# Second attention: row scores five heads ahead, outputs in three banks and scaled behind the last maxima

**Trace summary.** How to read it: one execution, slowest core, us unless ns; L and a number is a source line. 1 busy time by engine, 2 the same in 40 slices (tenths; PEclk the granted TensorE clock), 3 DMA queues, 4 the chain that set the end, 5 groups by cost and what they waited for, 6 DMA issues and landing times. The chain is left out here.

```text
span 256.4 us, 4228 instructions; the slowest of 8 cores (250.0 to 256.4 us)
## 1 busy us (share of the span) xinstructions
PE 212.7 (83%) x1613; PEld 150.1 (59%) x1613; DVE 181.3 (71%) x383; ACT 95.0 (37%) x152; POOL 35.9 (14%) x37
## 2 busy tenths in 40 slices
PE   8489999994007999999899977998969566999993
PEld 2279999964003656556465633565646342788882
DVE  3569999997787999999996566776674654243342
ACT  2326000131113553535565312345756562233230
POOL 2310000000002000000000002324854561000000
PEclk9979999999556999999999999999985957799999
DMA  6655941000635000000000000045000000000001
GB/s 133 199 135 177 223 135 56 0 3 0 71 89 205 4 3 1 0 3 0 0 1 3 0 5 4 20 116 143 5 3 0 6 1 0 3 0 3 0 3 41
DMA packets 17291, 11.49 MB, mean 45 GB/s; under 512 B 9571, under 2 KB 14835, under 8 KB 17267
## 3 DMA queue, kind: packets, MB, share of 16 engines
q1 hardware_dynamic: 12566, 10.63, 15.3%
q10 hardware_dynamic: 4704, 0.58, 1.4%
HBM read 9.81 MB, written 1.38 MB: 44 GB/s over the span
## 5 line engine op out<-in xcount | busy, mean ns | idle before, releaser
L993 PE MATMUL banks<-row_memory,w_hi 128*128 128x256 f16 (+1 forms) x264 | 56.7, 325 | 0.0
L259 PE MATMUL banks<-w_hi 128*128 128x512 f16 x75 | 25.3, 475 | 22.1 <-PEq L896 17.9
L1019 PE MATMUL banks<-w_hi,arena 128*128 128x256 f16 x192 | 35.1, 273 | 1.4 <-DVE arena L1070 1.3
L993 PEld LDWEIGHTS banks<-row_memory,w_hi 128*128 128x128 f16 x264 | 26.3, 100 | 14.1 <-ACT row_memory L946 0.9
L993 PE MATMUL banks<-row_memory,w_lo 128*128 128x256 f16 (+1 forms) x132 | 32.1, 325 | 0.0
L1070 DVE TENSOR_TENSOR arena<-arena 128x512 f16<-128x512 f32 x24 | 16.5, 688 | 22.0 <-ACT arena L960 22.0
L259 PEld LDWEIGHTS banks<-w_hi 128*128 128x128 f16 x75 | 8.1, 115 | 33.1 <-issue 29.0
L953 ACT ACTIVATE arena<-banks,c_ge 128x512 f32<-128x512 f32 x24 | 16.3, 681 | 28.4 <-PE banks L993 28.4
L396 ACT ACTIVATE w_hi<-wf 128x1024 f16<-128x1024 f32 x12 | 12.7, 1057 | 34.1 <-DVE wf L377 24.4
L654 PE MATMUL banks<-arena,con 128*128 128x128 f32 x208 | 25.0, 275 | 0.0
L654 PEld LDWEIGHTS banks<-arena,con 128*128 128x128 f32 x208 | 24.0, 192 | 0.0
(11 more groups left out here) (169 smaller groups left out, 336.6 us busy)
## 6 DMA issues: line engine op xcount, KB each, us to landing
arena<-in_b_qkv_t SPq DMA_DIRECT2D x1, 1280.0 KB, 6.0
arena<-in_gate_scale_t SPq DMA_DIRECT2D x4, 256.0 KB
arena<-in_up_scale_t SPq DMA_DIRECT2D x4, 256.0 KB
arena<-in_down_scale_t SPq DMA_DIRECT2D x4, 256.0 KB
row_memory<-in_x SPq DMA_DIRECT2D x4, 128.0 KB, 3.4
con<-in_consts SPq DMA_DIRECT2D x1, 512.0 KB, 16.4
row_memory<-in_x_rows SPq DMA_DIRECT2D x1, 512.0 KB, 15.7
xna<-scratch SPq DMA_DIRECT2D x4, 128.0 KB
```

What stands on the lines that cost most here:

```text
L259: nc.tensor.matmul(o, w_hi[0][:, F - P:F], w_hi[0][:, F - ROWS:F], start=True, stop=True)
L993: ins = nc.tensor.matmul(o[:, g * rows:(g + 1) * rows][:, cols], w[:, c:c + P], xx[:, kt, cols], start=n == 0, stop=n == 3 * KT - 1)
L1019: ins = nc.tensor.matmul(down_tile(j), v[i % R][:, g * rows + j * P:g * rows + (j + 1) * P], w[:, c:c + D], start=False, stop=end and v is ...
```

**Starting point.**

- median of 3 runs: 258.93 us
- profiled execution, its time: 258.35 us
- its span on the slowest core: 256.4 us
- spans of the 8 cores: 250.0 to 256.4 us
- TensorE matmul busy: 212.7 us (83%)
- VectorE busy: 181.3 us (71%)
- ScalarE busy: 95.0 us (37%)
- GpSimd busy: 35.9 us (14%)
- mean granted TensorE clock of that core: 0.919

**Task.**

```python
x = x + _L0_attn_a_ref(_layernorm(x), ...)
x = x + _L0_ffn_ref(_layernorm(x), ...)
x = x + _L0_attn_b_ref(_layernorm(x), w_qkv, b_qkv)
x = x + _L0_ffn_ref(_layernorm(x), ...)
...
# _L0_attn_b_ref: B, S, D = 4, 512, 256; 16 heads of 16
q = q * cos + _rotate_half(q) * sin
k = k * cos + _rotate_half(k) * sin
scores = jnp.einsum('bhqd,bhkd->bhqk', q, k) / norm
scores = jnp.where(causal, scores, mask_value)
attn = jax.nn.softmax(scores, axis=-1)
out = jnp.einsum('bhqk,bhkd->bhqd', attn, v)
```

**Patch.** Output rows of heads are collected in chunks of six (6, 6, 4) in three banks (6, 7 and 3) and no longer in chunks of four in two banks, so no bank is used twice. VectorE scales the first two chunks after the maxima of all heads. Row scores run five heads ahead. Within a step the order is now always column scores, row scores, output rows. The filling matmuls ahead of and within the steps, the order of the first heads, the place of the low part of the values on GpSimd and of the turned maxima on ScalarE are changed as well.

```diff
-CHUNK = 4
+CHUNK = 6
...
-        FILLED = {2: 4, 4: 2}
-        LEAD = 4
+        AHEAD = 5
+        PAIRED = 4
...
         def score_base(n):
-            return ring * (n % 2) if n < LEAD else 0
+            return ring * (n % 2) if n < PAIRED else 0
 
         def out_bank(c):
-            return bank(6 + c % 2)[:, 0:QT * CHUNK * OW].rearrange("p (j n c) -> p j n c", j=QT, c=OW)
+            return bank((6, 7, 3)[c])[:, 0:QT * CHUNK * OW].rearrange("p (j n c) -> p j n c", j=QT, c=OW)
...  GpSimd
-                        if n == 1:
+                        if n == 2:
                             pool.wait_ge(s["b_vhi_ready"], 1)
                             nc.gpsimd.tensor_tensor(va[:, :, :, HD:2 * HD], vf, va[:, :, :, 0:HD], ALU.subtract
                                                     ).then_inc(s["b_vlo_ready"], 1)
...  ScalarE
                     probabilities(1)
+                    probabilities_hi(1)
                     act.wait_ge(s["b_v_out"], 1)
                     act.wait_ge(s["b_heads_set"], 1)
                     nc.scalar.copy(va[:, :, :, 0:HD], vf).then_inc(s["b_vhi_ready"], 1)
-                    probabilities_hi(1)
-                    max_hi(2)
-                    for n in range(2, steps):
-                        if n < NH:
-                            probabilities(n)
-                            if n % 2 and (n + 1) // 2 + 1 < NH // 2:
-                                max_hi((n + 1) // 2 + 1)
-                            probabilities_hi(n)
+                    for n in range(2, NH):
+                        if n % 2 == 0 and n // 2 + 1 < NH // 2:
+                            max_hi(n // 2 + 1)
+                        probabilities(n)
+                        probabilities_hi(n)
...  TensorE
-                            if n >= 1 and (n >= LEAD or n % 2 == 0 or n == 3):
-
-                                pe.wait_ge(s["b_max_taken"], QT * (n - 1 if n >= LEAD else n - 2) + k + 1)
+                            if n >= 2:
+
+                                pe.wait_ge(s["b_max_taken"], QT * (n - 1 if n > PAIRED else n - 2) + k + 1)
...
-                        if n % CHUNK == 0 and n >= 2 * CHUNK:
-                            pe.wait_ge(s["b_o_read"], n // CHUNK - 1)
...
                     row_scores(2)
                     row_scores(3)
                     pe.wait_ge(s["b_rope_sum"], 6)
-                    for j in range(2):
-                        project_values(j)
+                    project_values(0)
+                    project_values(1)
+                    row_scores(4)
                     pe.wait_ge(s["b_rope_sum"], 8)
                     column_scores(0)
-                    for j in range(2, RT):
-                        project_values(j)
+                    project_values(2)
                     max_turn(1)
                     column_scores(1)
-                    for n in range(steps):
-                        if n == 0:
-                            keep_clock(bank(3), 2)
-                        if n in FILLED:
-                            keep_clock(bank(3), FILLED[n])
-                        elif n % 2 == 0 and n < NH:
+                    row_scores(5)
+                    project_values(3)
+                    row_scores(6)
+                    keep_clock(bank(3), 3)
+                    max_turn(2)
+                    keep_clock(bank(3), 4)
+                    column_scores(2)
+                    row_scores(7)
+                    column_scores(3)
+                    row_scores(8)
+                    values(0)
+                    values(1)
+                    for n in range(4, steps):
+                        if n % 2 == 0 and n < NH - 2:
                             keep_clock(bank(3), 1)
-                        if n % 2 == 0 and 2 <= n and n // 2 + 1 < NH // 2:
+                        if n % 2 == 0 and n // 2 + 1 < NH // 2:
                             max_turn(n // 2 + 1)
-
-                        if n % 2 and n + LEAD < NH:
-                            row_scores(n + LEAD)
-                        if 2 <= n < NH:
+                        if n < NH:
                             column_scores(n)
-                        if n % 2 == 0 and n + LEAD < NH:
-                            row_scores(n + LEAD)
-                        if 0 <= n - 2 < NH:
-                            values(n - 2)
+                        if n + AHEAD < NH:
+                            row_scores(n + AHEAD)
+                        values(n - 2)
...  VectorE
                     def rows_out(c):
 
-                        dve.wait_ge(s["b_av_done"], CHUNK * (c + 1))
-                        T = out_bank(c)
-                        link(nc.vector.reciprocal(rec[:], T[:, :, :, 2 * HD]))
-                        both = T[:, :, :, 0:2 * HD].rearrange("p j n (x c) -> p (j n) c x", x=2)
-                        nc.vector.tensor_reduce(osc[:].rearrange("p j n c -> p (j n) c"), both, AX.X, ALU.add
-                                                ).then_inc(s["b_o_read"], 1)
-                        dve.wait_ge(s["b_o_read"], c + 1)
...
+                        size = min(CHUNK, NH - c * CHUNK)
+                        dve.wait_ge(s["b_av_done"], c * CHUNK + size)
+                        T = out_bank(c)[:, :, 0:size]
+                        r, o = rec[:, :, 0:size], osc[:, :, 0:size]
+                        link(nc.vector.reciprocal(r, T[:, :, :, 2 * HD]))
+                        for j in range(QT):
+                            ins = nc.vector.tensor_reduce(o[:, j], T[:, j, :, 0:2 * HD].rearrange(
+                                "p n (x c) -> p n c x", x=2), AX.X, ALU.add)
+                        link(ins)
...
                     maxima(2)
                     maxima(3)
+                    maxima(4)
                     values_out(range(2))
                     max_lo(1)
+                    maxima(5)
                     values_out(range(2, RT))
-                    for n in range(steps):
-                        if n + LEAD < NH:
-                            maxima(n + LEAD)
-                            if n % 2 and (n + 1) // 2 + 1 < NH // 2:
-                                max_lo((n + 1) // 2 + 1)
-                        if n in (CHUNK + 2, 2 * CHUNK + 2):
-                            rows_out(n // CHUNK - 1)
-                    rows_out(2)
+                    maxima(6)
+                    for n in range(2, NH - 2):
+                        if n % 2 == 0:
+                            max_lo(n // 2 + 1)
+                        if n + AHEAD < NH:
+                            maxima(n + AHEAD)
+                    rows_out(0)
+                    rows_out(1)
                     for n in range(NH - SHARED, NH):
...
-                    rows_out(3)
+                    rows_out(2)
```

More of the change, by code:

```diff
@@ L107 @@
 b_max_in0 b_max_in1 b_kq_ready b_exp_ready b_phi_ready b_plo_ready b_plo_shared b_av_done
-exp_table_asked b_pads_set b_o_read
+exp_table_asked b_pads_set
 """.split()
@@ L1548, in rows_out @@
                     def rows_out(c):
-                        dve.wait_ge(s["b_av_done"], CHUNK * (c + 1))
-                        T = out_bank(c)
-                        link(nc.vector.reciprocal(rec[:], T[:, :, :, 2 * HD]))
-                        both = T[:, :, :, 0:2 * HD].rearrange("p j n (x c) -> p (j n) c x", x=2)
-                        nc.vector.tensor_reduce(osc[:].rearrange("p j n c -> p (j n) c"), both, AX.X, ALU.add
-                                                ).then_inc(s["b_o_read"], 1)
-                        dve.wait_ge(s["b_o_read"], c + 1)
[L1557 to L1560, removed]
+                        size = min(CHUNK, NH - c * CHUNK)
[7 more added lines that the diff above has]
+                        link(ins)
+                        link(nc.vector.tensor_tensor(o, o, r.unsqueeze(3).broadcast_to([P, QT, size, HD]), ALU.mult))
+                        xo = X[:, 0:QT, c * CHUNK * HD:(c * CHUNK + size) * HD].rearrange("p j (n c) -> p j n c", c=HD)
+                        link(nc.vector.tensor_tensor(xo, xo, o, ALU.add))
                     maxima(0)
```

**Outcome.** Run time went down by 3.0%.

The changed kernel takes 251.54 us (median of 5 runs, 250.53 to 251.69) against 259.41 us for the kernel before in the same comparison. The ratio is 0.9697, with a 95% interval of 0.9656 to 0.9738: 3.0% faster, about 7.9 us. In five executions (286.19 and 261.39 us of the kernel before, 274.65 us with the odd steps turned, 280.23 and 255.09 us with both parts put back) one die, four of the chip's eight cores, ran longer at a lower clock than the other; the ratios leave them out, the medians do not.

What follows compares the result with a forecast made beforehand. TensorE was taken to set the pace of the second attention, whose savings reach the end one for one. The terms -3.3 - 1.5 + 0.5 + 0.8 = -3.5 us gave 255.5 us, range 252.8 to 259.5 us.

Steps and rivals of the forecast that it cites:

- the pace of the undisturbed heads: Second attention, heads 2 to 7: 1.90 us a head, the base against which 2.73 us up to head 11 was counted.
- The stall of the first chunk: Heads 7 to 11: transpose of maxima waits 1.93 us for VectorE's scaling; removing wait and half clock saves 3.3 us.
- The half clock behind it: Clock at 0.50 for 192 to 196 us behind the first chunk's wait; should mostly go, within the 3.3 us.
- The second chunk: At 200 to 204 us: an equally long wait with fewer matmuls left; removing it saves an estimated 1.5 us.
- The late chunks: Two chunks of six heads scaled behind the last maxima delay the last heads' low parts: estimated 0.8 us more.
- The longer start: Two more row scores and seven clock-keeping matmuls before first output rows, values' low part one head later: estimated 0.5 us.
- The fear that TensorE would idle in the new start: Strongest opposing case: TensorE idles in the longer start and at VectorE's late chunks, clock falls as long; near 261 us.

Runs made afterwards that it cites:

- both parts put back: Changed kernel with row scores four heads ahead again and, in odd steps, ahead of the column scores; 255.51 us, ratio 0.9898 against the kernel before.

**Why the prediction was wrong.**

**The measured cause.** The largest part is what the prediction named: VectorE no longer scales a chunk of outputs between two heads' maxima. With this part alone the kernel took 253.54 us against 260.03 (ratio 0.9746), and the attention stage shrank by 5.7 of the 8.05 us that the whole change takes from it. The other 2.35 us come from the pair of a lead of five and the new order (always column scores, row scores, output rows within a step). With the order and lead alone, and the chunks back among the maxima, the kernel took 255.67 us and the stage shrank by 4.25 us; the two parts together bring less than their sum of 9.95 us.

**Where it failed: the pace of the undisturbed heads was taken as given.** The prediction read 1.90 us a head from head 2 to head 7 and counted the change as removing only what lay above that. But 1.90 was itself a mean of a step of 1.4 us and one of 2.3 us, as core 1 of the kernel before shows (1398 are row scores, 1421 at 64 columns the first column scores of a head, the one before them at 179.24 us):

```profile
179.65 0.38 PE L1398 MATMUL banks<-arena 65*128 65x512 f16 x1
...
180.93 0.39 PE L1398 MATMUL banks<-arena 65*128 65x512 f16 x1 [0.27 <-DVE nmax L1536]
...
181.49 0.19 PE L1421 MATMUL banks<-arena 67*128 67x64 f16 x1
...
182.86 0.20 PE L1421 MATMUL banks<-arena 67*128 67x64 f16 x1
```

In the long step, of 2.25 us, two row scores stood with only output rows between them; the second waited 0.27 us for VectorE to empty the one pair of banks, and the column scores stood behind both. After the change the heads stand 1.37 to 1.72 us apart, and heads 4 to 7, where no chunk was scaled before either, fell from 5.9 to 4.3 us. The prediction's sum had no term for the order within a step or for the longer lead, and gave no reason for leaving them out. Each is needed: with the old order in odd steps put back, the kernel took 255.28 us and the stage grew by 2.7 us. With a lead of four put back, it took 253.25 us and the stage grew by 2.85 us. There the transpose of the maxima waited for VectorE, which cost 1.3 us on the two cores at full clock; the rest goes with a fall of the clock in the start on the six others. With both put back, the growth was 2.95 us, little more than for one.

**The stall of the first chunk: right, slightly low.** Forecast 3.3 us for heads 7 to 11. With the late outputs alone they fell from 11.2 to 7.25 us (medians of eight cores), 3.95 us.

**The half clock behind it: right, and a core of the kernel before measures it.** On core 6 of that kernel the same wait came, 1.94 us of the transpose for VectorE, but the granted clock stayed at 1.00, as its busy-time view shows:

```profile
184.00:188.00 4.00, 1.79 (x29) 1.17 (x27) 3.73 (x8) 1.53 (x3) 2.34 (x2) 1.00 0.02 5
188.00:192.00 4.00, 3.69 (x58) 2.69 (x59) 2.37 (x6) 3.26 (x7) 2.75 (x2) 1.00 0.00 1
192.00:196.00 4.00, 2.74 (x47) 1.92 (x43) 3.48 (x8) 2.55 (x4) 2.76 (x2) 1.00 0.01 5
```

Core 6 took 9.0 us for heads 7 to 11, core 1, whose clock was 0.50 from 192 to 196 us, took 10.9, and a kernel without the chunk there 7.25. So about 1.75 us were the wait itself and 1.9 us the 1.2 GHz level behind it. That is read from one core against another, not from a run made for it. The kernel with the order and lead alone has such a pair in larger number: four cores at clock 1.00 took 8.36 us for these heads, two whose clock fell for most of them 10.9.

**The second chunk: 1.5 us forecast, 2.2 us in the run with the outputs alone** (heads 11 to 15 from 7.9 to 5.7 us). With the whole change only 1.1 us of it is left, 6.8 us: the column scores of head 12 reach TensorE before the DMA of their maxima has landed. Timeline of core 1 of the kernel after:

```profile
193.55 0.20 PE L1419 MATMUL banks<-arena 67*128 67x64 f16 x1
...
195.81 0.19 PE L1419 MATMUL banks<-arena 67*128 67x64 f16 x1 [0.82 <-DMA arena<-mxh]
```

A step of 2.26 us stands there among steps of 1.4 to 1.6. All eight cores have this wait, of 0.82 to 1.11 us. With a lead of five the row scores run out before head 11, so nothing stands between its column scores and those of head 12 but output rows. The runs bear this out: with the odd steps turned back but the lead of five kept, the wait was 0.76 to 1.17 us; with the lead of four put back, alone or with the old order, 0.30 us at most; with the late outputs alone there was none. So the longer lead gives back some of its gain here.

**The costs: both forecast too high.** The late chunks were to cost 0.8 us at the end; with them alone, head 15 to the end took 5.9 us against 5.55, and 5.6 in the whole change. The longer start was to cost 0.5 us; head 4 starts 25.0 us into the stage after and 25.1 before by the medians of the cores, so it cost nothing there. One premise was also off: of the work said to be moved to the start, two row scores are new, but seven clock-keeping matmuls stood ahead of the first output rows before the change as well, as the kernel and both traces show.

**The sum.** The forecast was -3.5 us and the stage gave -8.05. The 4.55 us between them are 2.35 for the missing pace, and the rest is in the sizes: the outputs alone were forecast at -3.3 - 1.5 + 0.8 = -4.0 us and gave -5.7, and the start was forecast at +0.5 and gave none. The fear that TensorE would idle in the new start and lose the clock there did not come true: the column scores of head 2 waited at most 0.81 us, and no core's clock fell between the first row scores and head 11. The fear was not idle, though. With the lead of four put back, and with it one row score fewer in the start, head 2 waited 1.13 to 1.56 us on six cores and all six lost the clock. Ahead of all that the change touches, in the projections at the very start of the stage, two cores of the kernel after had the clock at 0.50 for a few us, cores 2 and 3, and none of the kernel before; core 2, the slowest, reached head 2 1.3 us later than the median core for it. Why is open. At the end the clock does fall to 0.50, as it did before.

**What to carry to other kernels.**

Before a pace is taken as the floor of a loop, look at single steps: if long and short ones alternate, the mean hides a wait that an order or one more step of lead can remove. Work for an engine that feeds the loop back (here VectorE's maxima) belongs behind the loop, even at the price of a third bank, because its wait can be paid again in half-clock matmuls, as on seven of the eight cores here. A lead and an order within a step can be two halves of one thing; test them apart and together before each is given a price. And read the clock of every core before a loss is put down to a wait: more than half of what the lead of four seemed to cost was a fall of the clock in the start.

**What the runs showed of the hardware.**

**VectorE waited for GpSimd where it read two operands from SBUF.** In the kernel before, the first chunk's multiplication of 128 elements a partition started at 189.08 us and took 1.27 us; the addition behind it, of the same size, took 0.29. Rows of both engines, from the timeline of the kernel before on core 1:

```profile
187.44 2.76 POOL L1276 TENSOR_TENSOR arena<-arena 128x640 f16<-128x640 f32 x2 [0.79 <-ACT arena L1319]
...
188.62 0.42 DVE L1554 TENSOR_REDUCE osc<-banks 128x128 f32<-128x256 f32 x1
...
190.38 0.29 DVE L1560 TENSOR_TENSOR row_memory<-row_memory,osc 128x128 f32<-128x128 f32 x1
```

GpSimd's two subtractions end at 190.20 us and the multiplication ends at 190.35 (189.08 + 1.27). The reduction out of the banks, in the midst of them, took its usual 0.42 us. With the chunk put back among the maxima of the new kernel both were long: the multiplication took 1.13 us and the addition 1.37, and the addition ended at 189.08 us, GpSimd's pair at 188.93 (186.12 + 2.81). Over the four chunks of the kernel before the multiplication took, as the view of its line gives minimum, median and maximum in ns:

```profile
L1557 DVE TENSOR_TENSOR osc<-osc,rec x4: 291/756/1272, 189.1 to 212.8; 128x128 f32<-128x128 f32 x4
```

So about 1 us of the stall of 1.9 us was this. The Trainium skill, in GPSIMD Engine Reference, section Specifications, says that GpSimd shares its SBUF interfaces with VectorE and that they contend when a VectorE instruction has two SBUF inputs; the traces agree, since the multiplication reads two SBUF operands and the reduction, which was not held, reads the banks. No run here took the contention away by itself.

**Behind waits of 0.9 to 2.3 us TensorE's clock fell on some cores and not on others.** During or just behind the same wait of 1.9 us it fell to 0.50 on seven cores of the kernel before and stayed at 1.00 on core 6 of the same run. Core 6's stage took 53.9 us, those of the seven other cores 55.5 to 56.0. With the chunk put back among the maxima of the new kernel, waits of 2.22 to 2.27 us stood on all eight cores, and the clock fell there on four of them. With a lead of four it fell on all six cores that had waited 1.13 to 1.56 us for head 2; with lead and order both put back it fell on two cores, which had waited 0.93 and 1.15 us, and not on three others that had waited 1.20, 1.56 and 1.58. With only the odd steps turned it did not fall behind a wait of 1.39 us.
